# Two-layer recurrent and attention block: how the second layer's attention products are laid out and summed, and how the first layer's mixing is applied

## The chip, the cores and the metric

One Trainium2 chip, one core. The metric is the device time of one execution of the whole program, in microseconds. Three executions of the kernel before took 1197.43 (median), 1195.85 and 1199.42.

## The reference, cut to what matters

The input `x` has 8192 rows (32 sequences of 256 tokens) of 128 features, all float32. Two layers follow each other, each `x = x + s * silu(g)` with `s` and `g` taken from the normalised input.

```python
# first layer, s: each of g, r, k, v from its own mix of a row and the row before it
mix(m, W, b) = (m * x + (1 - m) * x_shift) @ W.T + b
acc = decay * acc + k * v                    # scan over the tokens
out = sigmoid(g) * norm_per_head(r * (acc + u * k * v)) @ Wo.T + bo
# first layer, g: each row goes through two of eight experts
# second layer, s: for every token, the 16 heads attend to one another
scores = einsum('bnhd,bngd->bnhg', q, k) / 8
out = einsum('bnhg,bngd->bnhd', softmax(scores), v) @ Wproj.T + bproj
# second layer, g: eight experts of three matmuls each, two of the eight weights nonzero
```

So the second layer's attention is 16 x 16 per token and head dimension 8: per token 2048 products for the scores and 2048 for the weighted values.

## The kernel before, in words

Work goes in 16 blocks of 512 tokens (`NT`), a block being 4 tiles (`TB`) of 128 tokens. Each engine has its own program (`block.sync`, `gpsimd`, `scalar`, `vector`, `tensor`), executed strictly in order; a wait on a semaphore holds up all that stands behind it on the same engine. The order is written out by hand, and there is no planner. Three stages follow one another: the first layer's recurrent part (`block0`), its experts on rows sorted by class (`tile0`), and, after residual, norms and gate, the second layer (`layer1`).

**First layer, `block0`.** Features lie on partitions. VectorE (DVE) normalises rows (`rows0`), PE transposes them, and ScalarE (ACT) copies them into `xnT`, one column longer than a sequence, so that a shifted view is the row before. For V and K, `project0` makes two products that add up in a bank, one with the weights times m on `xnT` (L1210), one with the weights times (1-m) on the shifted view (L1211). For R and G (`MIXED`), GpSimd (POOL) forms `diff` (`differences`, L457), DVE makes two mixed inputs from it (`mix0`, L910), and PE takes one product each (L1208). Then come `kv0` (L894), the scan and `wkv0` (L900, L902), `rw` (L904), centering on PE (L1186), the sum of squares, inverse root, and the output product. POOL also scatters the normalised rows to memory (`scatter`, L447) and adds a bias (`add_bias`, L451).

**Second layer, `layer1`.** Tokens lie on partitions. Per tile t: PE makes q, k, v in bank 1 or 2 (`qkv1`, L1322), ACT copies k and v to `kvs` (`copy_kv`, L688), DVE multiplies q by k (`product`, L1036), sums over d (`scores`, L1040), takes the maximum per head (`maxima`, L1044) and subtracts it (`less_maxima`, L1055; for t=0 POOL does this, L501). ACT takes the exponentials into `A` (`exps`, L682), DVE their sums (`denominators`, L1059) and reciprocals (`inverses`, L1063). POOL multiplies by v (`weigh_v`, L495), with the key head g outermost in `av`:

```python
a_b = A[t % 2].rearrange("p (h g) -> p g h", h=H).unsqueeze(3).to_broadcast([P, H, H, HD])
v_b = kvs[:, t, :, HD:2 * HD].unsqueeze(2).to_broadcast([P, H, H, HD])
```

The sum over g is a DVE reduction that reads with a step of 128 elements (`sum_av`, L1069) for t = 0, 1, 3, and for t = 2 (`PE_AV`) 16 accumulating products with the identity, two PE instructions each (`sum_heads`, L1345). DVE scales by the reciprocals (`heads_out`, L1076). Per block PE transposes and projects (`heads_T`, `project`), ACT copies half of the result (`copy_sp`), and POOL's `add_x` multiplies, adds the bias (L516), multiplies and adds x (L514, L519, L522).

In between run the eight experts: PE's `hidden1` (L1296, two instructions per matmul) and `out1` (L1186), ACT's `relu_hidden` (L656) and `weigh_expert` (L663), POOL's `add_expert` (L509). Which of these an attention step stands behind is fixed by the four `layer1` functions.

## Time and profile before

| | us |
|---|---|
| median of 3 executions | 1197.43 |
| profiled execution, its own time | 1199.8 |
| span of the profiled execution | 1198.0 |
| PE busy / DVE busy / POOL busy / ACT busy | 991.8 / 989.2 / 688.9 / 641.1 |

The profile is of another execution than the three, 0.2% above their median; 1.8 us of its time lie outside the span. Busy shares are over the whole span, and the stages differ: the recurrent part ends near 228 us, the first layer's experts near 498, and the second layer's blocks begin at 577.

### The profile page before, as it was taken

The numbers are of one execution on the slowest core, as the hardware profiler recorded it, in microseconds if no ns is written. First come the engines' busy times: TensorE is split into PE (matmuls) and PEld (weight loads), VectorE is DVE, ScalarE is ACT, GpSimd is POOL, SyncE is SP. The second block draws the span as 40 slices with busy tenths as digits, with TensorE's granted clock in tenths as the row PEclk, the third lists the DMA queues.
The fourth block names the chain that finished last, engine by engine and source line by source line (L and its number), as shares of the span: only waits on it lengthen the run. The fifth ranks groups of instructions, "written<-read, shape, count | busy, mean of one in ns | idle before, by whom it ended". The sixth has DMA issues, their size and how long they took to land.

```text
span 1198.0 us, 20697 instructions
## 1 busy us (share of the span) xinstructions
PE 991.8 (83%) x5708; PEld 752.6 (63%) x5709; DVE 989.2 (83%) x1511; ACT 641.1 (54%) x1661; POOL 688.9 (58%) x447
## 2 busy tenths in 40 slices
PE   0678778799999999559888888988789887898883
PEld 0345545599999999558455555655556555565552
DVE  7679999566666666593999999999999999999992
ACT  1245555444444444257466666756667566675662
POOL 0365665122222222200468888888888889888885
PEclk9889999899999999855799999998999889988886
DMA  9940000011111111330000000000000000000000
GB/s 252 238 122 22 26 26 18 14 37 35 35 36 34 33 31 35 87 83 1 1 10 2 19 18 18 18 14 5 18 18 18 8 10 18 18 18 4 14 10 18
DMA packets 61247, 43.24 MB, mean 36 GB/s; under 512 B 7177, under 2 KB 54675, under 8 KB 61217
## 3 DMA queue, kind: packets, MB, share of 16 engines
q1 hardware_dynamic: 56864, 34.45, 11.8%
q0 software_dynamic: 4352, 8.43, 2.2%
q8 instruction: 14, 0.23, 0.1%
q14 instruction: 17, 0.13, 0.0%
HBM read 21.03 MB, written 17.90 MB: 32 GB/s over the span
## 4 chain that ended last, share of the span: by engine, by line
DVE 31%; PE 30%; issue 18%; POOL 13%; SPq 3%; DMA 2%; ACT 2%; DVEq 1%; POOLq 1%; ACTq 0%
PE bank L1256 11%; PE bank L1267 11%; DVE work L1036 6%; DVE work L1069 6%; POOL work L495 5%; DVE work L1055 3%; PE bank L1186 2%; POOL wts L519 2%; DMA xs<-work 2%; POOL work L509 2%; POOL wts L516 2%; POOL work L514 2%; DVE work L1040 2%; DVE work L1044 1%; SPq L376 1%
## 5 line engine op out<-in xcount | busy, mean ns | idle before, releaser
L1296 PE MATMUL bank<-work,l_sb 128*128 128x512 f32 x512 | 268.2, 649 | 67.2 <-ACT work L656 67.2
L495 POOL TENSOR_TENSOR work<-work 128x2048 f32<-128x2048 f32 x64 | 260.5, 4071 | 51.4 <-ACT work L682 51.4
L1296 PEld LDWEIGHTS bank<-work,l_sb 128*128 128x128 f32 x512 | 94.7, 203 | 161.3 <-ACT work L656 86.6
L509 POOL TENSOR_TENSOR work<-work 128x512 f32<-128x512 f32 x128 | 166.6, 1301 | 35.2 <-ACT work L663 32.2
L482 POOL DMA_INDIRECT gs<-work x72 | 71.0, 985 | 200.0 <-DVE work L961 195.0
L1186 PEld LDWEIGHTS bank<-l_sb,wts 128*128 128x128 f32 x1024 | 144.4, 206 | 62.1 <-issue 49.1
L1069 DVE TENSOR_REDUCE work<-work 128x128 f32<-128x2048 f32 x48 | 178.3, 3715 | 3.4 <-POOL work L495 3.4
L663 ACT ACTIVATE work<-bank,work 128x128 f32<-128x128 f32 x512 | 146.3, 374 | 30.3 <-PE bank L1186 29.7
L1186 PE MATMUL bank<-l_sb,wts 128*128 128x128 f32 x1024 | 145.6, 289 | 1.3 <-ACT work L663 1.3
L1036 DVE TENSOR_TENSOR work<-bank,work 128x2048 f32<-128x2048 f32 x64 | 146.0, 2281 | 0.3
L1040 DVE TENSOR_REDUCE work<-work 128x256 f32<-128x2048 f32 x64 | 145.5, 2273 | 0.0
L1256 PE MATMUL bank<-work 128*128 128x128 f32 x1152 | 141.5, 277 | 0.0
L1267 PE MATMUL bank<-wts,work 128*128 x1152 | 140.2, 275 | 0.0
L1256 PEld LDWEIGHTS bank<-work 128*128 128x128 f32 x1152 | 135.7, 194 | 0.0
L1267 PEld LDWEIGHTS bank<-wts,work 128*128 128x128 f32 x1152 | 134.2, 192 | 0.0
L609 ACT ACTIVATE work<-bank 128x128 f32<-128x128 f32 x72 | 20.0, 278 | 154.0 <-PE bank L1248 154.0
L656 ACT ACTIVATE work<-bank,cols_sb 128x512 f32<-128x512 f32 x128 | 88.9, 694 | 23.0 <-PE bank L1296 22.8
L682 ACT ACTIVATE work<-work 128x256 f32<-128x256 f32 x64 | 26.7, 417 | 137.1 <-DVE work L1055 119.8
L656 ACT ACTIVATE wts<-bank,cols_sb 128x512 f32<-128x512 f32 x128 | 89.2, 696 | 18.6 <-PE bank L1296 18.6
L951 DVE COPY work<-wts 128x1032 f32 x72 | 50.3, 699 | 48.4 <-issue 47.5
L967 DVE TENSOR_SCALAR work<-bank,work 128x128 f32<-128x128 f32 x288 | 80.8, 344 | 6.3 <-PE bank L1256 4.3
L615 ACT ACTIVATE work<-bank,work 128x128 f32<-128x128 f32 x288 | 81.6, 373 | 1.6 <-PE bank L1256 1.4
(170 smaller groups left out, 1570.7 us busy)
## 6 DMA issues: line engine op xcount, KB each, us to landing
xs<-work SPq DMA_DIRECT2D x8, 580.5 KB, 13.5
work<-xs SPq DMA_DIRECT2D x72, 64.5 KB
x_all<-in_x SPq DMA_DIRECT2D x8, 512.0 KB, 7.3
wts<-gs SPq DMA_DIRECT2D x8, 512.0 KB, 7.2
work<-s_all SPq DMA_DIRECT2D x16, 256.0 KB, 2.4
out<-wts SPq DMA_DIRECT2D x16, 256.0 KB, 2.3
wts<-in_w1b SPq DMA_DIRECT2D x1, 2322.0 KB, 17.6
l_sb<-in_l SPq DMA_DIRECT2D x3, 512.0 KB
```

The lines of the kernel that those rows point to most:

```text
L495: nc.gpsimd.tensor_tensor(av[t % 2].rearrange("p (g h d) -> p g h d", g=H, h=H), a_b, v_b, ALU.mult).then_inc(b_av.sem, 1)
L509: nc.gpsimd.tensor_tensor(y[p], y[p], ysc[e % 2], ALU.add).then_inc(b_ya.sem, 1)
L615: r = av_(hs[b][:, c, :], banks[2 + 2 * b][:, c * P:(c + 1) * P], ACT.Relu, bias=wc[b][:, 0, FF + c:FF + c + 1])
L656: av_((h1s, h2s)[n - 1][e % 2][:, :], banks[4 + k % 2][:, :], ACT.Relu, bias=col((C_LB1, C_LB2)[n - 1] + e)).then_inc(b_hs.sem, 1)
L663: r = av_(ysc[e % 2][:, j * P:(j + 1) * P], banks[6][:, j * P:(j + 1) * P], ACT.Copy, scale=cw[:, tile_of(i, j), e])
L1036: v.tensor_tensor(prod.rearrange("p (h g d) -> p h g d", h=H, g=H), q_b, k_b, ALU.mult).then_inc(b_qk.sem, 1)
L1040: own_at["scores"] = own.add(v.tensor_reduce(S[t % 2], prod.rearrange("p (s d) -> p s d", d=HD), X, ALU.add))
L1069: v.tensor_reduce(red, av[t % 2].rearrange("p (g o) -> p o g", g=H), X, ALU.add).then_inc(b_avr.sem, 1)
L1186: last = mm(dst[:, j * P:(j + 1) * P], src[:, j * P:(j + 1) * P], rhs, start=True, stop=True)
L1256: last = mm(banks[2 + 2 * b + e][:, c * P:(c + 1) * P], wc[b][:, e, c * P:(c + 1) * P], xsT[b], start=True, stop=True)
L1267: last = mm(banks[6 + b][:, 0:P], hs[b][:, n, :], w2x[:, bass.ds(cl + e, 1), c, :], start=(n == 0), stop=(n == 2 * FC - 1))
L1296: mm(banks[4 + k % 2][:, :], l_sb[n - 1][:, e, :], xT[p] if n == 1 else h1s[e % 2], start=True, stop=True).then_inc(b_h.sem, 1)
```

## The change

First layer: `MIXED`, `mix`, `diff`, `differences` and `mix0` are gone. R and G are made like V and K, with two products each that add up in a bank; DVE makes four more scaled copies of the weights before the first block.

Second layer: for t = 1 to 3, `av` has the layout (h, c, g) with the key head innermost and 9 rows c per head: ACT writes the exponentials into row 8, POOL writes its products with v (kept as (d, g) by `copy_kv`) into rows 0 to 7, and one contiguous DVE reduction of 2304 elements gives the sums of the products and the denominators together. The reciprocals and the scaling of these three tiles become one instruction each. Tile 0 keeps the old layout, in `av0`, with its own exponentials and denominators; its sum is the one that PE makes, in bank 0. DVE subtracts the maximum for all four tiles. `mx` and `rden` lie in bank 7. `copy_kv` is two copies. In place of ACT's `copy_sp` and POOL's bias addition, DVE has `half_sp`, which reads bank 3. DVE's order in `layer1` and the place of `sum_heads` in PE's change. The diff, its core:

```diff
-PE_AV = (2,)
-POOL_MAX = (0,)
+HG = HD + 1
+NSUM = TB - 1
 G_, R_, K_, V_ = 0, 1, 2, 3
-MIXED = (R_, G_)
...
-mix = {m: [part(NT) for _ in range(2)] for m in MIXED}
-diff = part(NT)
...
-kvs = lay(part(TB * 2 * P), "p (j h c) -> p j h c", j=TB, h=H)
+ks, vs1 = (lay(part(TB * P), "p (j c) -> p j c", j=TB) for _ in range(2))
...
-av = [part(H * H * HD) for _ in range(2)]
+av = [lay(part(H * HG * H), "p (h c g) -> p h c g", h=H, c=HG) for _ in range(2)]
...
-A = [part(H * H) for _ in range(2)]
-mx = [part(H) for _ in range(2)]
-den, rden = part(TB * H), part(TB * H)
-red = part(P)
+A0, den0, rden0 = part(H * H), part(H), part(H)
+red = lay(part(NSUM * H * HG), "p (j h c) -> p j h c", j=NSUM, h=H)
...
+av0 = wts[:, 6 * NT:6 * NT + H * H * HD]
+mx = [banks[7][:, n * H:(n + 1) * H] for n in range(2)]
+rden = lay(banks[7][:, 2 * H:(2 + NSUM) * H], "p (j h) -> p j h", j=NSUM)
...
-    def differences(n, p, first=False):
-        pool.wait_ge(a_xnT.sem, a_xnT.at(n, 1))
-        if not first:
-            pool.wait_ge(a_mix.sem, a_mix.at(n, 0))
-        nc.gpsimd.tensor_tensor(byseq(diff), xnT[p][:, :, 1:SEQ + 1], xnT[p][:, :, 0:SEQ], ALU.subtract).then_inc(a_d.sem, 1)
...
         for p in (1, 0):
             i = r * 2 + (2 - p)
-            differences(i + 2, p)
             scatter(i + 3, 1 - p)
             add_bias(i - 1)
...
-    def weigh_v(i, t, first):
...
-        s_, n = av_summed((t + 2) % TB)
-        if t >= 2:
-            pool.wait_ge(s_.sem, s_.at(i, n))
-        elif not first:
-            pool.wait_ge(s_.sem, s_.at(i, n - s_.per))
-        a_b = A[t % 2].rearrange("p (h g) -> p g h", h=H).unsqueeze(3).to_broadcast([P, H, H, HD])
-        v_b = kvs[:, t, :, HD:2 * HD].unsqueeze(2).to_broadcast([P, H, H, HD])
-        nc.gpsimd.tensor_tensor(av[t % 2].rearrange("p (g h d) -> p g h d", g=H, h=H), a_b, v_b, ALU.mult).then_inc(b_av.sem, 1)
...
+        if t == 0:
+            if not first:
+                pool.wait_ge(b_avp.sem, b_avp.at(i, 0))
+            a_b = A0.rearrange("p (h g) -> p g h", h=H).unsqueeze(3).to_broadcast([P, H, H, HD])
+            v_b = vs1[:, t, :].rearrange("p (g d) -> p g d", g=H).unsqueeze(2).to_broadcast([P, H, H, HD])
+            nc.gpsimd.tensor_tensor(av0.rearrange("p (g h d) -> p g h d", g=H, h=H), a_b, v_b, ALU.mult).then_inc(b_av.sem, 1)
+        else:
+            a = av_of(p, t)
+            a_b = a[:, :, HD, :].unsqueeze(2).to_broadcast([P, H, HD, H])
+            v_b = vs1[:, t, :].rearrange("p (d g) -> p d g", g=H).unsqueeze(1).to_broadcast([P, H, HD, H])
+            nc.gpsimd.tensor_tensor(a[:, :, 0:HD, :], a_b, v_b, ALU.mult).then_inc(b_av.sem, 1)
...
         pool.wait_ge(b_th.sem, b_th.at(i, 1))
         nc.gpsimd.tensor_tensor(gy, th1, y[p], ALU.mult).then_inc(b_gy.sem, 1)
-        pool.wait_ge(b_sp.sem, b_sp.at(i, 1))
-        nc.gpsimd.tensor_tensor(byt(sp1), byt(sp1), hbp.unsqueeze(1).to_broadcast([P, TB, P]), ALU.add).then_inc(b_sb.sem, 1)
         pool.wait_ge(b_gy.sem, b_gy.at(i, 1))
         pool.wait_ge(b_sb.sem, b_sb.at(i, 1))
...
-    def copy_sp(i):
-        act.wait_ge(b_s.sem, b_s.at(i, 1))
-        act.wait_ge(b_fin.sem, b_fin.at(i, 0))
-        av_(sp1, banks[3][:, :], ACT.Copy, scale=0.5).then_inc(b_sp.sem, 1)
...
-    def exps(i, t):
+    def exps(i, p, t, first):
         act.wait_ge(b_sc.sem, b_sc.at(i, t + 1))
-        av_(A[t % 2], S[t % 2], ACT.Exp, scale=0.125).then_inc(b_a.sem, 1)
+        if t == 0:
+            av_(A0, S[t % 2], ACT.Exp, scale=0.125).then_inc(b_a.sem, 1)
+        else:
+            if t == NSUM or not first:
+                act.wait_ge(b_avr.sem, b_avr.at(i, t - 2))
+            av_(av_of(p, t)[:, :, HD, :], S[t % 2].rearrange("p (h g) -> p h g", h=H), ACT.Exp, scale=0.125).then_inc(b_a.sem, 1)
...
-        av_(kvs[:, t], banks[1 + t % 2][:, 0:3 * P].rearrange("p (h c) -> p h c", h=H)[:, :, HD:3 * HD], ACT.Copy).then_inc(b_kv.sem, 1)
+        qkv = banks[1 + t % 2][:, 0:3 * P].rearrange("p (h c) -> p h c", h=H)
+        v_h = qkv[:, :, 2 * HD:3 * HD]
+        if t == 0:
+            av_(vs1[:, t, :].rearrange("p (h d) -> p h d", h=H), v_h, ACT.Copy)
+        else:
+            av_(vs1[:, t, :].rearrange("p (d h) -> p d h", h=H), v_h.rearrange("p h d -> p d h"), ACT.Copy)
+        av_(ks[:, t, :].rearrange("p (h d) -> p h d", h=H), qkv[:, :, HD:2 * HD], ACT.Copy).then_inc(b_kv.sem, 1)
...
         expert_step(i, p, 4)
-        exps(i, 2)
-        if not first:
-            copy_sp(i - 1)
+        exps(i, p, 2, first)
...
-            if n in MIXED:
-                continue
             v.tensor_scalar(wm[:, n, 0, :], w4_sb[:, n, :], col(C_MIX + n), None, ALU.mult)
             r = v.tensor_scalar(wm[:, n, 1, :], w4_sb[:, n, :], omm[:, n:n + 1], None, ALU.mult)
...
-    def mix0(n, p):
-        dve.wait_ge(a_d.sem, a_d.at(n, 1))
-        for m in MIXED:
-            last = v.scalar_tensor_tensor(byseq(mix[m][p]), byseq(diff), col(C_MIX + m), xnT[p][:, :, 0:SEQ], ALU.mult, ALU.add)
-        last.then_inc(a_mix.sem, 1)
...
         v.scalar_tensor_tensor(oT, th[p], 1.0, banks[7][:, :], ALU.add, ALU.mult).then_inc(a_oT.sem, 1)
-        if left >= 2:
-            dve.wait_ge(a_proj.sem, a_proj.at(i, 4))
-            mix0(i + 2, p)
...
-    mix0(0, 0)
     kv0(0)
     wkv0(0)
     rows0(2, 0, None)
-    mix0(1, 1)
...
-        k_b = kvs[:, t, :, 0:HD].unsqueeze(1).to_broadcast([P, H, H, HD])
+        k_b = ks[:, t, :].rearrange("p (g d) -> p g d", g=H).unsqueeze(1).to_broadcast([P, H, H, HD])
...
-        r = v.tensor_reduce(mx[t % 2], S[t % 2].rearrange("p (h g) -> p h g", h=H), X, ALU.max)
-        if t in POOL_MAX:
-            r.then_inc(b_mx.sem, 1)
-        else:
-            own_at["maxima"] = own.add(r)
+        own_at["maxima"] = own.add(v.tensor_reduce(mx[t % 2], S[t % 2].rearrange("p (h g) -> p h g", h=H), X, ALU.max))
...
     def less_maxima(i, t):
-        if t in POOL_MAX:
-            return
...
-    def denominators(i, t):
-        dve.wait_ge(b_a.sem, b_a.at(i, t + 1))
-        own_at["den"] = own.add(v.tensor_reduce(den[:, t * H:(t + 1) * H], A[t % 2].rearrange("p (h g) -> p h g", h=H), X, ALU.add))
...
+        dve.wait_ge(b_a.sem, b_a.at(i, 1))
+        own_at["den"] = own.add(v.tensor_reduce(den0, A0.rearrange("p (h g) -> p h g", h=H), X, ALU.add))
...
+        own_at["rden0"] = own.add(v.reciprocal(rden0, den0))
...
+    def heads_out0(i):
+        dve.wait_ge(b_avp.sem, b_avp.at(i, 1))
+        dve.wait_ge(dve_own, own_at["rden0"])
+        v.tensor_tensor(o1[:, 0:P].rearrange("p (h d) -> p h d", d=HD), banks[0][:, 0:P].rearrange("p (h d) -> p h d", d=HD),
+                        rden0.unsqueeze(2).to_broadcast([P, H, HD]), ALU.mult).then_inc(b_of.sem, 1)
+    def sum_av(i, p, t, first=False):
+        dve.wait_ge(b_av.sem, b_av.at(i, t + 1))
+        if t == 1 and not first:
+            dve.wait_ge(b_of.sem, b_of.at(i, 0))
+        v.tensor_reduce(red[:, t - 1], av_of(p, t), X, ALU.add).then_inc(b_avr.sem, 1)
+    def inverses(i):
+        dve.wait_ge(b_avr.sem, b_avr.at(i, NSUM))
+        own_at["rden"] = own.add(v.reciprocal(rden, red[:, :, :, HD]))
+    def heads_out(i):
+        dve.wait_ge(dve_own, own_at["rden"])
+        v.tensor_tensor(o1[:, P:TB * P].rearrange("p (j h d) -> p j h d", h=H, d=HD), red[:, :, :, 0:HD],
+                        rden.unsqueeze(3).to_broadcast([P, NSUM, H, HD]), ALU.mult).then_inc(b_of.sem, 1)
+    def half_sp(i):
+        dve.wait_ge(b_s.sem, b_s.at(i, 1))
+        dve.wait_ge(b_fin.sem, b_fin.at(i, 0))
+        v.scalar_tensor_tensor(byt(sp1), byt(banks[3][:, :]), 0.5, hbp.unsqueeze(1).to_broadcast([P, TB, P]),
+                               ALU.mult, ALU.add).then_inc(b_sb.sem, 1)
...
+    def layer1(i, p, first=False):
+        if not first:
+            sum_av(i - 1, 1 - p, 2)
         product(i, 0)
-        if not first:
-            heads_out(i - 1, 2)
-            denominators(i - 1, 3)
         scores(i, 0)
-        if not first:
-            inverses(i - 1, 3)
         maxima(i, 0)
         less_maxima(i, 0)
         if not first:
-            sum_av(i - 1, 3)
+            sum_av(i - 1, 1 - p, 3)
         product(i, 1)
         if not first:
-            heads_out(i - 1, 3)
-        denominators(i, 0)
+            inverses(i - 1)
         scores(i, 1)
-        inverses(i, 0)
+        if not first:
+            heads_out(i - 1)
         maxima(i, 1)
         less_maxima(i, 1)
-        if not first:
-            dve.wait_ge(b_oTp.sem, b_oTp.at(i - 1, 1))
-        sum_av(i, 0)
         product(i, 2)
-        heads_out(i, 0)
-        denominators(i, 1)
+        denominators0(i)
         scores(i, 2)
-        inverses(i, 1)
+        inverses0(i)
         maxima(i, 2)
         less_maxima(i, 2)
-        sum_av(i, 1)
+        sum_av(i, p, 1, first)
         product(i, 3)
-        heads_out(i, 1)
-        denominators(i, 2)
         scores(i, 3)
-        inverses(i, 2)
+        if not first:
+            half_sp(i - 1)
+            dve.wait_ge(b_oTp.sem, b_oTp.at(i - 1, 1))
+        heads_out0(i)
         maxima(i, 3)
         less_maxima(i, 3)
     route()
     layer1(0, 0, first=True)
     with dve.Fori(0, (NB - 2) // 2) as r:
-        own.enter(r, 2 * (4 * TB - len(POOL_MAX)))
+        own.enter(r, 2 * (2 * TB + 3))
         layer1(r * 2 + 1, 1)
         layer1(r * 2 + 2, 0)
     own.leave((NB - 2) // 2)
-    layer1(NB - 1, 1, last=True)
-    sum_av(NB - 1, 2)
-    denominators(NB - 1, 3)
-    dve.wait_ge(dve_own, own_at["rden"])
-    heads_out(NB - 1, 2)
-    inverses(NB - 1, 3)
-    sum_av(NB - 1, 3)
-    dve.wait_ge(dve_own, own_at["rden"])
-    heads_out(NB - 1, 3)
+    layer1(NB - 1, 1)
+    sum_av(NB - 1, 1, 2)
+    sum_av(NB - 1, 1, 3)
+    inverses(NB - 1)
+    heads_out(NB - 1)
+    half_sp(NB - 1)
...
-            if m in MIXED:
-                pe.wait_ge(a_mix.sem, a_mix.at(n, 1))
-                mm(dst, w4_sb[:, m, :], byseq(mix[m][p]), start=True, stop=True).then_inc(a_proj.sem, 1)
-            else:
-                mm(dst, wm[:, m, 0, :], xnT[p][:, :, 1:SEQ + 1], start=True, stop=False)
-                mm(dst, wm[:, m, 1, :], xnT[p][:, :, 0:SEQ], start=False, stop=True).then_inc(a_proj.sem, 1)
+            mm(dst, wm[:, m, 0, :], xnT[p][:, :, 1:SEQ + 1], start=True, stop=False)
+            mm(dst, wm[:, m, 1, :], xnT[p][:, :, 0:SEQ], start=False, stop=True).then_inc(a_proj.sem, 1)
...
+    def sum_heads(i, first=False):
+        pe.wait_ge(b_av.sem, b_av.at(i, 1))
+        if not first:
+            pe.wait_ge(b_oT.sem, b_oT.at(i, 0))
         for g in range(H):
-            last = mm(banks[7][:, t * P:(t + 1) * P], ident[:, :], av[t % 2][:, g * P:(g + 1) * P], start=(g == 0), stop=(g == H - 1))
+            last = mm(banks[0][:, 0:P], ident[:, :], av0[:, g * P:(g + 1) * P], start=(g == 0), stop=(g == H - 1))
...
-    def weights_T(p, loads):
+    def weights_T(i, p, loads, first):
         pe.wait_ge(b_cld[p], loads * 16)
+        if not first:
+            pe.wait_ge(b_sb.sem, b_sb.at(i - 2, 1))
...
         qkv1(i, p, 1, first)
         expert_step(i, p, 0, first)
-        if not first:
-            sum_heads(i - 1, 3)
         hidden_step(i, p, 1)
-        weights_T(p, loads)
+        weights_T(i, p, loads, first)
         out1(i, 0)
         qkv1(i, p, 2)
         biases(i)
         expert_step(i, p, 2)
         if not first:
             heads_T(i - 1)
-        sum_heads(i, 0, first)
         expert_step(i, p, 3)
         qkv1(i, p, 3)
+        sum_heads(i, first)
         expert_step(i, p, 4)
-        sum_heads(i, 1)
         if not first:
             project(i - 1)
         expert_step(i, p, 5)
         if not last:
             qkv1(i + 1, 1 - p, 0, loads=loads + p)
         expert_step(i, p, 6)
-        sum_heads(i, 2)
         expert_step(i, p, 7, last=last)
     pe.wait_ge(wb_in, WB_ALL)
@@ -1405,7 +1359,6 @@
         layer1(r * 2 + 2, 0, r + 2)
```

## Rows read from the trace of the kernel before

**Rows 1.** The page: busy time, share of the span and instructions of each engine.

```profile
PE 991.8 (83%) x5708; PEld 752.6 (63%) x5709; DVE 989.2 (83%) x1511; ACT 641.1 (54%) x1661; POOL 688.9 (58%) x447
```

**Rows 2.** Busy time by stretch, with TensorE's granted clock: recurrent part; thirteen second-layer blocks.

```profile
78.92:198.00 119.08, 98.10 (x396) 61.20 (x396) 112.28 (x188) 65.84 (x99) 72.16 (x68) 0.92 0.08 25
...
646.45:1132.77 486.32, 424.34 (x2082) 282.75 (x2081) 473.51 (x391) 319.00 (x806) 416.49 (x221) 0.94 0.05 15
```

**Rows 3.** Order of time, DVE: a block's first product, in blocks 0 and 1.

```profile
576.98 2.29 DVE L1036 TENSOR_TENSOR work<-bank,work 128x2048 f32<-128x2048 f32 x1
...
609.73 2.28 DVE L1036 TENSOR_TENSOR work<-bank,work 128x2048 f32<-128x2048 f32 x1
```

**Rows 4.** Groups by form, 646.45 to 1132.77 us: busy, mean ns of one | idle before.

```profile
L495 POOL TENSOR_TENSOR work<-work 128x2048 f32<-128x2048 f32 x52 | 211.7, 4070 | 39.9 <-ACT work L682 39.9
L1069 DVE TENSOR_REDUCE work<-work 128x128 f32<-128x2048 f32 x39 | 145.0, 3717 | 0.0
L509 POOL TENSOR_TENSOR work<-work 128x512 f32<-128x512 f32 x104 | 135.3, 1301 | 26.5 <-ACT work L663 24.1
...
L1040 DVE TENSOR_REDUCE work<-work 128x256 f32<-128x2048 f32 x52 | 118.2, 2272 | 0.0
...
L1055 DVE TENSOR_TENSOR work<-work 128x256 f32<-128x256 f32 x40 | 40.8, 1019 | 1.4
...
L1076 DVE TENSOR_TENSOR work<-work 128x128 f32<-128x128 f32 x39 | 21.6, 553 | 0.0
L1059 DVE TENSOR_REDUCE work<-work 128x16 f32<-128x256 f32 x52 | 21.3, 410 | 11.2 <-ACT work L682 11.2
...
L501 POOL TENSOR_TENSOR work<-work 128x256 f32<-128x256 f32 x13 | 8.6, 659 | 0.0
...
L1076 DVE TENSOR_TENSOR work<-bank,work 128x128 f32<-128x128 f32 x13 | 3.6, 278 | 0.0
```

**Rows 5.** One line's instructions: DVE L1055, durations in ns (min/median/max).

```profile
L1055 DVE TENSOR_TENSOR work<-work x48: 424/426/2006, 587.2 to 1169.5; 128x256 f32<-128x256 f32 x48
```

**Rows 6.** Order of time, DVE and POOL: start, duration in us.

```profile
721.33 4.07 POOL L495 TENSOR_TENSOR work<-work 128x2048 f32<-128x2048 f32 x1 [1.29 <-ACT work L682]
...
733.87 4.07 POOL L495 TENSOR_TENSOR work<-work 128x2048 f32<-128x2048 f32 x1
...
722.84 0.28 DVE L1076 TENSOR_TENSOR work<-bank,work 128x128 f32<-128x128 f32 x1
...
736.26 1.97 DVE L1055 TENSOR_TENSOR work<-work 128x256 f32<-128x256 f32 x1
```

**Rows 7.** Who waited for whom, 646.45 to 1132.77 us: total, times, longest.

```profile
ACT work L682 <- DVE work L1055: 100.1, 39, 4.9
```

**Rows 8.** Order of time, PE, one second-layer block.

```profile
717.43 3.81 PE L1345 MATMUL bank<-work,ident 128*128 128x128 f32 x32
721.07 1.88 PE L1296 MATMUL bank<-work,l_sb 128*128 128x512 f32 x4
722.79 1.05 PE L1186 MATMUL bank<-l_sb,wts 128*128 128x128 f32 x8
723.68 0.81 PE L1322 MATMUL bank<-wqkv_sb,work 128*128 128x384 f32 x2
```

**Rows 9.** Order of time, recurrent part: DVE, then PE.

```profile
78.92 0.75 DVE L904 SCALAR_TENSOR_TENSOR work<-bank,cols_sb,work 128x512 f32<-128x512 f32 x1
...
113.17 2.49 DVE L910 SCALAR_TENSOR_TENSOR work<-work,cols_sb 128x512 f32<-128x512 f32 x2
...
197.60 0.75 DVE L904 SCALAR_TENSOR_TENSOR work<-bank,cols_sb,work 128x512 f32<-128x512 f32 x1
...
112.71 1.16 PE L1186 MATMUL bank<-center,work 128*128 128x128 f32 x8 [1.22 <-DVE work L904]
...
118.03 1.88 PE L1208 MATMUL bank<-work,w_sb 128*128 128x512 f32 x4
119.75 1.04 PE L1181 MATMUL bank<-ident,work 128*128 128x128 f32 x8
```

More of the change, by code:

```diff
@@ L346, in byseq, with av_of @@
             return ap.rearrange("p (b t) -> p b t", b=NSEQ)
-        def av_summed(t):
-            pe = [u for u in range(TB) if u in PE_AV]
-            no = [u for u in range(TB) if u not in PE_AV]
-            return (b_avp, pe.index(t) + 1) if t in pe else (b_avr, no.index(t) + 1)
+        def av_of(p, t):
+            return av[(p + t - 1) % 2]
         block = ctx.enter_context(nc.Block())
@@ L434, in _ @@
             pool.sem_inc(b_gy.sem, 1)
+            pool.sem_inc(b_sb.sem, 1)
             pool.sem_inc(out_done, 16)
@@ L462, in _ @@
             scatter(0, 2)
-            differences(1, 1)
             scatter(1, 3)
             scatter(2, 0)
-            differences(2, 0)
             scatter(3, 1)
@@ L470, in _ @@
                     i = r * 2 + (2 - p)
-                    differences(i + 2, p)
                     scatter(i + 3, 1 - p)
                     add_bias(i - 1)
-            differences(NB - 1, 1)
             for n in range(NB - 4, NB):
@@ L725, in layer1 @@
                 weigh_expert(i, p, 0)
-                exps(i, 0)
+                exps(i, p, 0, first)
                 start_y(i, p, first)
@@ L732, in layer1 @@
                     copy_oT(i - 1)
-                exps(i, 1)
+                exps(i, p, 1, first)
                 expert_step(i, p, 3)
@@ L743, in layer1 @@
                 expert_step(i, p, 6)
-                exps(i, 3)
+                exps(i, p, 3, first)
                 expert_step(i, p, 7, last=last)
@@ L1062, in inverses, with inverses0 @@
+            def inverses0(i):
                 dve.wait_ge(dve_own, own_at["den"])
[L1063 to L1077 removed]
+                own_at["rden0"] = own.add(v.reciprocal(rden0, den0))
```

50 lines of the change are left out of this document (9 added, 41 removed).

## The prediction

> **What bounds the kernel now.** The page's busy times come first [rows 1]. PE and DVE are level at 83% of the span, and that average misleads: it runs over stages with different limits. The windows by stretch separate them [rows 2]. In the thirteen second-layer blocks DVE is busy 473.5 of 486.3 us (97%), POOL 416.5 (86%), PE 424.3 (87%); one block takes 486.3/13 = 37.4 us. In the recurrent part DVE is busy 112.3 of 119.1 us. So DVE sets the end of both stages that the change touches; the experts of the first layer, in between, are untouched.
>
> The groups by form then say what fills DVE [rows 4]. Two reductions of 2048 elements stand there: L1040 reads contiguously and takes 2.27 us, L1069 reads with a step of 128 elements and takes 3.72. Two small operations have means far above what their size asks: L1055 has 1.02 where its median is 0.43 [rows 5], and L1076 has 0.55 where the same operation with one operand in a bank has 0.28 [rows 4]. The order of time shows why [rows 6]: L1055 at 736.26 took 1.97 and ended as POOL's L495 of 733.87 did, while L1076 with a bank operand at 722.84 took 0.28 in the middle of POOL's L495 of 721.33. A DVE operation with both inputs in SBUF stands still while POOL computes; one with a bank operand does not. The list of waits shows who pays: ACT's exponentials wait 100.1 us for L1055, 39 times [rows 7].
>
> **Second layer, DVE, per block.** Removed: three strided sums of 3.72 become contiguous ones of 2304 elements, by L1040's rate 2.27 x 2304/2048 = 2.55, so 3.5 saved (upper end for the new sum: L1069's rate, 4.18, with no saving and 1.4 lost; the access is L1040's, so I take that). Stalls of L1055, 3 x (1.02 - 0.43) = 1.8, and of L1076, 3 x (0.55 - 0.28) = 0.8, go, since `mx` and `rden` lie in a bank. Three denominators at 0.41, of which 0.33 is not overlapped: 1.0. The wait of L1059 for ACT, 11.2/13 = 0.9, goes since tile 0's denominator now stands behind a product. Merged reciprocals and scalings: 0.2. Together 8.2. Added: one more subtraction of 0.35, `half_sp` at 0.67 (it has the form and size of L904, 0.75 less overlap [rows 9]), and about 0.25 where `scores` now follows its product with nothing between: 1.3. So DVE needs 37.4 - 6.9 = 30.5.
>
> **POOL.** It was busy 416.5/13 = 32.0; the subtraction of 0.66 [rows 4] and one 512-element addition of 1.24 go: 30.1. The unknown is the new product. The row of the old one, with as many elements, says 4.07; L509's rate per element (1.27 for 512) would say 5.1; nothing excludes a gain, down to DVE's ratio of contiguous to strided, 4.07 x 2.27/3.72 = 2.5. I take 4.07 as the nearest. The Trainium skill, "GPSIMD Engine Reference", section 3.1 on per-element cost, calls a product of two tensor inputs bound by the one read port and gives 4.50 us for 2048 elements; by that figure POOL would need 1.3 more per block, the chain below 0.65 more, and the whole would come to 1116.
>
> **PE.** An expert step is 1.72 + 0.89 = 2.6, a sum over heads 3.65, a q,k,v product 0.65 (starts to starts) [rows 8]. Eight steps, one sum, four such products and some 2.9 of transposes, biases and projection (24 small products and 8 transposes at the 0.11 of L1186 there) make 30 at full clock; at the granted 0.94 [rows 2] 32. PE's sum moves from tile 2 to tile 0 at no cost. ACT loses one copy of 512 elements and makes four copies two; its 319/13 = 24.5 [rows 2] leaves that covered, up to 6 us per block.
>
> So three engines end near 30 to 32, and what closes the loop between them decides. The longest chain that I find goes over two blocks: POOL's product for tile 1 (4.05); DVE from its sum to the next block's subtraction for tile 1 (24.9 of the 30.5); exponential 0.45; two expert steps, q,k,v and the sum over heads, 9.9 on PE and ACT; exponential 0.45; POOL from tile 2's product to the next tile 1, 23.7. That is 63.4, or 31.7 per block. Before, 1.0 per block is lost beside such sums (37.4 - 473.5/13); I add 0.8 and take 32.5.
>
> The blocks: fifteen at 37.4 - 32.5 = 4.9 give 73. Block 0 took 32.75 [rows 3]; it saves a sum's share and DVE's scalings but waits for POOL, 2.5. The last block's sums fall beside POOL's last product, 2.5, and at the end of the chain two POOL additions go, 2.5. Second layer: 80.5.
>
> **First layer.** Per block `mix0` goes (2.49, of which 1.0 is stall by POOL's addition [rows 9]) and POOL's `differences`. Eleven blocks took 197.60 - 78.92 = 118.7, 10.8 each. Without 2.4, DVE would run into its wait for the sum of squares, 1.0 later than the reduction could start, so 9.4 to 9.6. PE issued its block from 112.71 to 120.7, 8.0, and gets two products of 512 more, 1.72 (start of L1208 to start of L1181): 9.7 at full clock. PE thus takes DVE's place; 9.8 with hand-over, 1.0 x 11 = 11 saved. Its gaps before the centering product vanish, so I take the clock at full; at the 0.92 of this stretch [rows 2] it is 10.5, and 3 saved. The four scaled weights (about 1.1) lie beside the input transfers, ahead of the first scatter; if that cover were gone, they cost 1.1. The removed differences stood once between scatters in the fill: nothing, or a gain.
>
> Sum: 80.5 + 11 = 91.5. The profiled execution took 1199.8, so 1108; the median of the runs is 2.4 below it, and by it the forecast is 1106.
>
> **What else could happen.**
>
> *POOL becomes the bound.* Its product writes rows of 128 with a gap of 16 and now fetches a new element of both inputs each time. At L509's rate, 5.1, POOL needs 30.1 + 3.1 = 33.2 and its waits 0.5 more: 33.7, 18 us more in all, 1124. For it: the product is the one operation with no row of its own form. Against: the old one with broadcast inputs is the fastest per element of POOL's in rows 4.
>
> *Coupling eats the gain.* Three engines in fixed order at 30 to 32 leave no slack; `half_sp` stands ahead of tile 3's subtraction on DVE and waits for the projection, which on PE stands behind the sum over heads and an expert step; behind it wait tile 3's exponential and ACT's queue. I find it ready 2.7 ahead of DVE. PE also clocks lower after each gap. At 34.5 per block: 2.0 x 15 more, and the first layer's clock at 0.92, 8 more: 1144.
>
> *Better than forecast.* DVE's own 30.5 plus the 0.5 that even a covered queue loses, 31.0: 1083.
>
> *The stalls stay.* If the port were held whatever the operands, 2.6 per block would return: 1145. The row at 722.84 speaks against it. 
>
> *Slower than before.* The one mechanism is POOL's product paying for its new pattern: with w for each of three products POOL needs 30.1 + 3(w - 4.07). The first layer and the ends give 16 or so, so the whole turns slower above 38.6 per block, at w = 6.9, that is 3.4 ns per element. The slowest rate in rows 4 is 2.6 (L501), but DVE's strided sum pays 1.6 times. At twice the old price, 8.1, a block takes 42.3 and the whole 1255.
>
> **Chances.** Forecast 0.45 (own range 1092 to 1120), better 0.17, POOL bound 0.15, coupling 0.13, stalls stay 0.03, partial mixtures ending within 0.3% 0.03, slower 0.04. The range takes in the better case and most of the coupling one: 1080 to 1140. Within 0.3% (3.6 us) is about what a measurement of this kernel can't tell from no change. Faster: 0.93, same 0.03, slower 0.04.
>
> **What would show it.** Second-layer block: about 32.5 from one block's first product to the next. The new sum at 2.5 to 2.6 on DVE; L1055's and L1076's successors with maxima near their medians; the new POOL product at 4.1. DVE busy near 30.5 per block and no longer alone at the top. Recurrent part: 9.8 per block, PE without gaps at a granted clock near 1.0. The forecast is wrong if the product takes over 5 us, if PE waits in each block lower its clock below 0.9, or if the contiguous sum stays above 3 us.

## Result, and the profile after

The kernel before took 1198.29 us (1195.85 to 1199.42, 4 runs), the changed one 1133.38 (1128.53 to 1139.48, 4 runs): ratio 0.9463, 95% interval 0.9412 to 0.9515, 65 us less. The profiled execution took 1131.4 with a span of 1129.6, against 1198.0 before.

The page of the changed kernel, first its busy times (they answer to [rows 1]), then its groups: busy time, mean ns of one | idle time just before them.

```profile
PE 978.5 (87%) x5772; PEld 747.7 (66%) x5773; DVE 857.9 (76%) x1403; ACT 648.7 (57%) x1709; POOL 655.6 (58%) x399
...
L479 POOL TENSOR_TENSOR work<-work 128x2048 f32<-128x2048 f32 x48 | 217.1, 4522 | 0.7 <-ACT work L655 0.7
...
L1033 DVE TENSOR_REDUCE work<-work 128x144 f32<-128x2304 f32 x48 | 122.4, 2550 | 56.1 <-POOL work L479 55.9
...
L1143 PE MATMUL bank<-ident,work 128*128 128x128 f32 x256 | 52.1, 351 | 95.6 <-DVE work L1042 49.8
...
L474 POOL TENSOR_TENSOR wts<-work 128x2048 f32<-128x2048 f32 x16 | 65.2, 4074 | 84.9 <-ACT work L651 84.9
```

DVE fell from 83% to 76%. L1033 is the contiguous sum, 2.55 us where the strided one took 3.72 [rows 4]. L479 is POOL's product in the new layout, 4.52 us; L474, tile 0's, whose output keeps the old order, still takes 4.07. Two waits are new or have grown from a few us: DVE sits 56 us before L1033 until POOL's product, and PE sits 50 us before its transposes (L1143) until DVE's scaling of the heads (L1042).

The windows of the changed kernel, recurrent part, then the same thirteen blocks as in [rows 2] (us, busy time and count of PE, PEld, DVE, ACT, POOL; granted clock of TensorE as a share of 2.4 GHz, DMA share, GB/s).

```profile
78.02:190.00 111.98, 111.14 (x459) 66.62 (x460) 85.06 (x167) 68.36 (x102) 59.57 (x57) 0.97 0.08 27
...
627.69:1071.77 444.08, 407.22 (x2082) 278.32 (x2081) 395.73 (x327) 325.07 (x846) 405.78 (x196) 0.97 0.05 16
```

In the recurrent part PE is busy 111.1 of 112.0 us: it has taken DVE's place. In the second layer a block takes 444.08/13 = 34.2 us, and no engine fills it: DVE 30.4, PE 31.3, POOL 31.2. Before, DVE filled 36.4 of 37.4.

From the order of time of both kernels, the 68.4 us of the span split as follows (a block is counted from its first product on DVE to the next one's).

| stretch | before | after | won | forecast |
| --- | --- | --- | --- | --- |
| start to the second layer's first product | 576.98 | 565.69 | 11.3 | 11 |
| block 0 | 32.75 | 29.03 | 3.7 | 2.5 |
| blocks 1 to 14 | 14 x 37.36 | 14 x 34.08 | 46.0 | 68.6 |
| block 15 to the end | 65.23 | 57.83 | 7.4 | 9.9 |

The shortfall sits in the steady block: 34.1 us instead of 32.5. Block 0 is no firm row: in the other trace of the same kernel (the first run below) it took 32.4 us, not 29.0, while its other blocks agree.

Who waited for whom in the changed kernel, 640 to 1080 us: total, times, longest.

```profile
ACT work L624 <- PE bank L1254: 54.5, 35, 3.5
...
DVE work L1033 <- POOL work L479: 45.0, 22, 2.8
...
PE bank L1143 <- DVE work L1042: 36.9, 13, 3.3
POOL work L487 <- ACT work L631: 31.6, 13, 3.5
```

These form a ring: PE waits for DVE, ACT for PE, POOL for ACT, DVE for POOL. Thirteen times in thirteen blocks PE waits some 2.8 us at `heads_T`. PE's queue has expert step 3, a q,k,v product, the sum over heads and expert step 4 behind those transposes. My theory for the first group of runs (A in the expectations) was that such a loop, closed once in two blocks, sets the pace and that PE's wait is part of it. The rivals: the wait at `heads_T` is itself the lost time (A'); or POOL, with its dearer product, is full and sets the pace alone (B). The loop of one block (C) was read only afterwards, from the trace of the run with shorter products.

### The profile page after: what moved, and what is told of

Its sections match the earlier page's. It is cut to its first block, busy times and chain, and to the rows that moved or that the text cites. A ratio compares the mean times of both kernels' runs of the same rounds, so it can differ in the third digit from the quotient of the medians.

```text
span 1129.6 us, 20668 instructions
## 1 busy us (share of the span) xinstructions
PE 978.5 (87%) x5772; PEld 747.7 (66%) x5773; DVE 857.9 (76%) x1403; ACT 648.7 (57%) x1709; POOL 655.6 (58%) x399
## 4 chain that ended last, share of the span: by engine, by line
PE 49%; DVE 20%; issue 13%; POOL 11%; DMA 2%; ACT 2%; SPq 1%; POOLq 0%; DVEq 0%; ACTq 0%
PE bank L1214 12%; PE bank L1225 11%; POOL work L479 6%; DVE work L998 5%; PE bank L1148 5%; PE bank L1254 5%; PE bank L1168 4%; PE bank L1169 4%; PE bank L1301 4%; DVE work L1033 3%; POOL work L487 3%; DVE work L1002 3%; PE bank L1143 3%; DVE st_all L757 1%; PE bank L1285 1%
## 5 line engine op out<-in xcount | busy, mean ns | idle before, releaser
L1254 PE MATMUL bank<-work,l_sb 128*128 128x512 f32 x512 | 253.7, 619 | 0.0
L479 POOL TENSOR_TENSOR work<-work 128x2048 f32<-128x2048 f32 x48 | 217.1, 4522 | 0.7 <-ACT work L655 0.7
L631 ACT ACTIVATE work<-bank,work 128x128 f32<-128x128 f32 x512 | 146.4, 369 | 45.6 <-PE bank L1148 30.8
L1148 PEld LDWEIGHTS bank<-l_sb,wts 128*128 128x128 f32 x1024 | 133.8, 193 | 56.6 <-issue 49.1
L1033 DVE TENSOR_REDUCE work<-work 128x144 f32<-128x2304 f32 x48 | 122.4, 2550 | 56.1 <-POOL work L479 55.9
L1148 PE MATMUL bank<-l_sb,wts 128*128 128x128 f32 x1024 | 136.0, 276 | 1.8 <-ACT work L631 1.8
L1143 PE MATMUL bank<-ident,work 128*128 128x128 f32 x256 | 52.1, 351 | 95.6 <-DVE work L1042 49.8
L474 POOL TENSOR_TENSOR wts<-work 128x2048 f32<-128x2048 f32 x16 | 65.2, 4074 | 84.9 <-ACT work L651 84.9
L1143 PEld LDWEIGHTS bank<-ident,work 128*128 128x128 f32 x256 | 39.6, 185 | 110.3 <-DVE work L1042 52.9
L439 POOL DMA_INDIRECT xs<-work x56 | 55.3, 987 | 56.3 <-DVE work L861 42.9
```

Source lines behind the costliest of these rows:

```text
L479: nc.gpsimd.tensor_tensor(a[:, :, 0:HD, :], a_b, v_b, ALU.mult).then_inc(b_av.sem, 1)
L631: r = av_(ysc[e % 2][:, j * P:(j + 1) * P], banks[6][:, j * P:(j + 1) * P], ACT.Copy, scale=cw[:, tile_of(i, j), e])
L1033: v.tensor_reduce(red[:, t - 1], av_of(p, t), X, ALU.add).then_inc(b_avr.sem, 1)
L1143: last = nc.tensor.transpose(banks[dst][:, j * P:(j + 1) * P], src[:, j, :], ident[:, :])
L1148: last = mm(dst[:, j * P:(j + 1) * P], src[:, j * P:(j + 1) * P], rhs, start=True, stop=True)
L1254: mm(banks[4 + k % 2][:, :], l_sb[n - 1][:, e, :], xT[p] if n == 1 else h1s[e % 2], start=True, stop=True).then_inc(b_h.sem, 1)
```

## Experiments

Ratios are to the kernel before on the same chip. The runs came in three groups of four, each group on its own chip: first the changed kernel again, transposes late, sum behind step 4 and shorter products; then the scaling ahead of the scores, the two further shifts and the one without the bank; then the remaining four. The order below is by what they tell. Between groups only the ratios are compared.

**The changed kernel again**, for comparison.

> The changed kernel, unedited, so that the others have it on the same chip. Every theory: about 1131, 34.1 us per second-layer block from one block's first product to the next.

1138.65 us, ratio 0.9473 (0.9458 to 0.9489); 34.3 us per block.

**Transposes late.** On PE `heads_T` goes behind expert step 3 and the q,k,v product, and ACT's copy of their result behind its own expert step.

```diff
-                    copy_oT(i - 1)
                 exps(i, p, 1, first)
                 expert_step(i, p, 3)
                 copy_kv(i, 3, first)
+                if not first:
+                    copy_oT(i - 1)
...
-                if not first:
-                    heads_T(i - 1)
                 expert_step(i, p, 3)
                 qkv1(i, p, 3)
+                if not first:
+                    heads_T(i - 1)
                 sum_heads(i, first)
```

> Only the place of the heads' transposes and their copy: behind expert step 3 and the next q,k,v product, just ahead of the sum over heads, which now waits for the copy. Theory A: PE's wait of 2.8 us per block for the scaled heads goes, but the exponentials of tile 1, 0.8 us later on DVE, hold ACT and so the same loop, and the sum waits some 0.7 for the copy: 0 to 1 us per block, 0 to 14 us in all. Theory A' (the wait itself is lost time): 2.8 us per block, 39 us. Theory B: no change.

1184.1 us, ratio 0.9849 (0.9832 to 0.9867): 45 us worse than the changed kernel, where every theory expected a gain or no change. PE no longer waits for the scaling, but the sum over heads shares its bank with the transposes and waits for ACT's copy. Order of time, PE, of this kernel:

```profile
871.86 0.60 PE L1144 MATMUL bank<-ident,work 128*128 128x128 f32 x4
876.39 6.52 PE L1302 MATMUL bank<-wts,ident 128*128 128x128 f32 x32 [3.93 <-ACT work L675]
```

Its windows before that wait and of the sum (the granted clock is the number behind POOL's count):

```profile
865.00:871.80 6.80, 6.46 (x30) 3.83 (x29) 6.77 (x8) 5.05 (x13) 6.51 (x4) 1.00 0.25 80
876.39:882.70 6.31, 6.31 (x32) 6.31 (x33) 3.47 (x5) 0.00 (x0) 4.71 (x2) 0.55 0.00 0
```

The sum took 6.52 us instead of 3.73, at a granted clock of 0.55, near the lower of the two levels (1.2 of 2.4 GHz). The wait of 3.9 us was thus followed by another 2.8 us lost at the lower clock. A wait was exchanged for a longer one, so this run did not test the removal of the first.

**Sum behind expert step 4.**

```diff
-                sum_heads(i, first)
                 expert_step(i, p, 4)
+                sum_heads(i, first)
```

> Only PE's order: the sum over heads of tile 0 (3.65 us) stands behind expert step 4 instead of ahead of it. Theory A (a loop over two blocks sets the pace: POOL's product for tile 1, DVE up to the scaling of the heads, PE's transposes, expert steps 3 and 4, POOL's additions and products): 3.65 us leave a loop that is run once in two blocks, so up to 1.8 us per block, 32.3, and 25 us in all, unless POOL's own 31.4 stops it sooner. Theory B (POOL is full and sets the pace alone): no change, within 3 us.

1130.06 us, ratio 0.9418 (0.9391 to 0.9446): 8.6 us better than the changed kernel, a third of theory A's 25 and more than B's 3. The swap takes 3.57 us out of the supposed loop in front of POOL; blocks alternate between 31.8 and 36.2 us, mean 33.9, and PE's wait for the scaling goes up to 4.0. The sum's place matters a little, but is not the cause. That another loop then closes at nearly the same length, with PE's wait still in it, is my reading; no run separates it.

**Shorter POOL products.** From block 1 on POOL multiplies 14 of the 16 heads in tiles 1 to 3; two heads' products are left out.

```diff
+                    n = H if first else H - 2
...
-                    nc.gpsimd.tensor_tensor(a[:, :, 0:HD, :], a_b, v_b, ALU.mult).then_inc(b_av.sem, 1)
+                    nc.gpsimd.tensor_tensor(a[:, 0:n, 0:HD, :], a_b, v_b, ALU.mult).then_inc(b_av.sem, 1)
```

> From the second block on POOL multiplies only 14 of 16 heads for tiles 1 to 3 (the other two heads of those tiles keep the first block's products, so this part of the computation is left out): 0.55 us less for each of three products per block. Theory A: three of them lie in the loop of two blocks, 0.8 us per block, 12 us in all. Theory B (POOL full): 1.65 us per block, 24 us. If neither, nothing.

1133.8 us, ratio 0.9438 (0.9422 to 0.9454): 5 us better, where A expected 12 and B 24. The product fell from 4.52 to 3.99, three per block, so 1.6 us less work for POOL, and the block lost 0.35 (34.29 to 33.94). POOL is not the pace; of the three only tile 2's product lies on the loop below. Eleven blocks in a row of this kernel take 34.1 us each, so its loop can be read off. Order of time of the version with shorter products, PE, POOL and DVE:

```profile
783.05 0.65 PE L1144 MATMUL bank<-ident,work 128*128 128x128 f32 x4 [2.12 <-DVE work L1043]
783.54 2.92 PE L1255 MATMUL bank<-work,l_sb 128*128 128x512 f32 x4
786.26 1.73 PE L1149 MATMUL bank<-l_sb,wts 128*128 128x128 f32 x8
...
788.47 3.73 PE L1302 MATMUL bank<-wts,ident 128*128 128x128 f32 x32
792.04 1.88 PE L1255 MATMUL bank<-work,l_sb 128*128 128x512 f32 x4
793.75 1.05 PE L1149 MATMUL bank<-l_sb,wts 128*128 128x128 f32 x8
...
796.23 1.27 POOL L488 TENSOR_TENSOR work<-work 128x512 f32<-128x512 f32 x1 [3.73 <-ACT work L632]
797.46 3.99 POOL L480 TENSOR_TENSOR work<-work 128x1792 f32<-128x1792 f32 x1
...
801.48 2.55 DVE L1034 TENSOR_REDUCE work<-work 128x144 f32<-128x2304 f32 x1 [1.42 <-POOL work L480]
...
816.56 0.54 DVE L1043 TENSOR_TENSOR work<-work,bank 128x384 f32<-128x384 f32 x1
...
817.15 0.66 PE L1144 MATMUL bank<-ident,work 128*128 128x128 f32 x4 [2.13 <-DVE work L1043]
...
1021.74 0.66 PE L1144 MATMUL bank<-ident,work 128*128 128x128 f32 x4 [2.12 <-DVE work L1043]
1022.23 1.88 PE L1255 MATMUL bank<-work,l_sb 128*128 128x512 f32 x4
...
1054.33 0.66 PE L1144 MATMUL bank<-ident,work 128*128 128x128 f32 x4 [2.29 <-DVE work L1043]
```

From start to start: transposes 0.49, expert step 3 4.28, q,k,v product 0.65, sum over heads 3.57, expert step 4 with ACT's weighting 4.19, POOL's addition 1.23, its product 4.02, then DVE from the sum of tile 2 to the end of the scaling 15.6: 34.1 together, the block. From the start of tile 2's sum to the end of the scaling DVE has no idle time. Expert step 4 takes PE 2.61 at full clock; step 3, just after the wait, took 4.28, at a granted clock of 0.60. In the last lines the same wait of 2.12 was not followed by a low clock (1.88, not 2.9, for the step's first product), and that block took 1054.33 - 1021.74 = 32.6. The next one, also at full clock, took 32.5. So in this kernel the low clock goes with 1.5 us of the block.

The changed kernel shows both kinds in order of time:

```profile
674.70 0.54 DVE L1042 TENSOR_TENSOR work<-work,bank 128x384 f32<-128x384 f32 x1
...
675.29 0.66 PE L1143 MATMUL bank<-ident,work 128*128 128x128 f32 x4 [2.68 <-DVE work L1042]
675.79 1.88 PE L1254 MATMUL bank<-work,l_sb 128*128 128x512 f32 x4
...
708.70 1.12 PE L1143 MATMUL bank<-ident,work 128*128 128x128 f32 x4 [3.10 <-DVE work L1042]
709.60 3.12 PE L1254 MATMUL bank<-work,l_sb 128*128 128x512 f32 x4
```

Of its fifteen waits at `heads_T`, nine are followed by a step at half clock (2.8 to 3.1 us for that product), six, every third or so, by one at full (1.88). The low clock is worth less here than in the kernel above: from block 2 on, blocks with a step at full clock took 33.4 to 33.6 us, the others 34.3 to 34.6. So it goes with about 1.0 us of a block that has it, some 0.6 on average, and even at full clock a block stays 1 us above the 32.5 of the forecast.

**Scaling ahead of the scores.** If that loop is the cause, the scaling is what to advance: on DVE it goes ahead of the 2.28 us reduction of tile 1's scores. Nothing is computed otherwise.

```diff
                     inverses(i - 1)
-                scores(i, 1)
-                if not first:
                     heads_out(i - 1)
+                scores(i, 1)
```

> Only DVE's order: the scaling of the heads follows the reciprocals at once, ahead of the scores of tile 1, so it ends 2.2 us earlier, and what stands behind it 0.1 later. Theory C (a loop of one block sets the pace: scaling, PE's transposes, expert step 3 at the low clock that PE's wait leaves, q,k,v, sum over heads, expert step 4, POOL's addition and product for tile 2, DVE's sum of it and on to the next scaling): 2.2 us and some 1.5 us of low clock leave that loop, but a second one through the exponentials of tile 1 (0.8 us behind the old scaling) stays: 0.5 to 1 us per block, 33.3, 7 to 14 us in all. Theory D (PE's wait is a symptom, and POOL's work of 31.4 us with its queueing is the pace): no change.

1109.32 us (1107.1 to 1112.88), ratio 0.9241 (0.9218 to 0.9264), against 0.9473 of the changed kernel. Window of thirteen blocks of this version:

```profile
626.69:1049.51 422.82, 399.23 (x2084) 271.46 (x2084) 398.58 (x326) 321.15 (x849) 408.07 (x197) 1.00 0.05 17
```

Its waits, 640 to 1080 us:

```profile
PE bank L1142 <- DVE work L1042: 22.3, 13, 2.2
DVE work L1033 <- POOL work L479: 20.4, 15, 2.5
```

A block takes 32.5 us, exactly the forecast for the change itself. PE's wait fell from 36.9 to 22.3, DVE's from 45.0 to 20.4, and the granted clock rose from 0.97 to 1.00. Moving one 0.55 us instruction by 2.3 us shortened the block by 1.66: the loop through the scaling is what held the block up. Theory D, no change, is refuted. Theory C is right in kind and too small in size: it expected 0.5 to 1 us per block and 7 to 14 in all, and the ratios differ by 28 us, because it counted on a second loop, through the exponentials of tile 1, to hold the rest back. How much of the 1.66 is the shorter path and how much the regained clock (after 14 of 15 waits the first product now runs in 1.88 us, before after 6 of 15) no run separates.

**Two further shifts on top.** The exponentials of tile 1 behind expert step 3 on ACT; and that together with the sum over heads behind expert step 4 on PE.

```diff
-                exps(i, p, 1, first)
                 expert_step(i, p, 3)
+                exps(i, p, 1, first)
...
-                sum_heads(i, first)
                 expert_step(i, p, 4)
+                sum_heads(i, first)
```

> The same, and on ACT the exponentials of tile 1 stand behind expert step 3. Theory C: now neither loop holds; what is left is DVE at 30.5, PE at 30.1 and POOL at 31.4 per block with their hand-overs: 31.5 to 32.3 per block, 25 to 35 us less than the changed kernel in all; PE's wait for the scaling under 0.5 us per block, its granted clock 0.98 or more. Theory D: no change, or slower, since POOL's product for tile 1 gets its input later.

> The same, and PE's sum over heads behind expert step 4. Theory C: 3.6 us of slack more in a loop that no longer holds: within 5 us of the run before this one. Theory D: as the swap alone, 8 us less than the changed kernel.

1114.68 (0.9276, 0.9254 to 0.9298) and 1110.53 (0.9238, 0.9212 to 0.9264). The exponentials' shift brings nothing. The intervals of the ratios overlap (0.9276 against 0.9241), but all four times of this kernel, 1113.0 to 1116.8 us, lie above the four of the scaling alone on the same chip, 1107.1 to 1112.9, so it is if anything 5 us slower. It is 24 us under the changed kernel where theory C expected 25 to 35, and PE still waits 1.9 us per block for the scaling, not under 0.5: the second loop that C named was not what remained. With the sum's shift the ratio is again that of the scaling alone, within the 5 us that C allowed.

**Without the bank.** The changed kernel with the maxima and the reciprocals in SBUF.

```diff
+        mx = [part(H) for _ in range(2)]
+        rden = lay(part(NSUM * H), "p (j h) -> p j h", j=NSUM)
...
-        mx = [banks[7][:, n * H:(n + 1) * H] for n in range(2)]
-        rden = lay(banks[7][:, 2 * H:(2 + NSUM) * H], "p (j h) -> p j h", j=NSUM)
```

> The changed kernel with the maxima and the reciprocals in SBUF instead of bank 7. If DVE's stalls behind POOL come back and lie on the path: two of the four subtractions and the scaling can meet a POOL product, about 1.3 us each as before; the loop of theory C holds two subtractions and the scaling: 1 to 3 us per block, 15 to 40 us in all. If DVE's slack (2.8 us of waiting per block) takes them up: within 5 us.

1188.57 us, ratio 0.9892 (0.9873 to 0.991): nearly all that the change wins in the second layer is gone, some 50 us, more than the 15 to 40 expected. Groups of this kernel by form, 640 to 1080 us:

```profile
L1011 DVE TENSOR_TENSOR work<-work 128x256 f32<-128x256 f32 x47 | 79.3, 1687 | 1.6
L1042 DVE TENSOR_TENSOR work<-work 128x384 f32<-128x384 f32 x12 | 31.1, 2592 | 0.0
```

Its window of thirteen blocks:

```profile
631.30:1119.42 488.12, 416.89 (x2081) 282.95 (x2080) 484.99 (x326) 324.88 (x847) 417.85 (x196) 0.91 0.05 15
```

Two rows in order of time, POOL and DVE:

```profile
886.99 4.51 POOL L479 TENSOR_TENSOR work<-work 128x2048 f32<-128x2048 f32 x1
...
887.89 3.90 DVE L1011 TENSOR_TENSOR work<-work 128x256 f32<-128x256 f32 x1
```

The subtraction at 887.89 needs 0.42 us of its own and ended 0.3 us after POOL's product (887.89 + 3.90 = 891.8; 886.99 + 4.51 = 891.5): it stood still while that product ran. Per block the four subtractions and the scaling take 4 x 1.69 + 2.59 = 9.3 us, with the bank 4 x 0.42 + 0.54 = 2.2. DVE is busy 485.0 of 488.1 us: it alone sets the pace again.

**Bank only**, in the kernel before: maxima of tiles 1 to 3, reciprocals of tiles 0, 1 and 3 in bank 7, TensorE's sum moved to bank 0.

```diff
+        mx = [mx0] + [banks[7][:, n * H:(n + 1) * H] for n in range(3)]
+        rden = [banks[7][:, (3 + t) * H:(4 + t) * H] for t in range(TB)]
+        rden[2] = rden2
...
+                if not first:
+                    pe.wait_ge(b_oT.sem, b_oT.at(i, 0))
...
-                    last = mm(banks[7][:, t * P:(t + 1) * P], ident[:, :], av[t % 2][:, g * P:(g + 1) * P], start=(g == 0), stop=(g == H - 1))
+                    last = mm(banks[0][:, 0:P], ident[:, :], av[t % 2][:, g * P:(g + 1) * P], start=(g == 0), stop=(g == H - 1))
```

> Only the bank part, put into the kernel before: the maxima of t = 1 to 3 and the reciprocals of t = 0, 1 and 3 lie in PSUM's bank 7, everything else as it was (layout, denominators, first layer). For that TensorE's sum of t = 2 goes to bank 0 and waits there for the copy of the transposed heads. Theory (the stalls lie on VectorE's path): the subtraction falls from 1.03 us to about 0.42 (3 per block) and the scaling of t = 0, 1 and 3 from 0.54 to about 0.28, so 2.6 us per block at most and 16 blocks: 42 us, 1160 us, ratio 0.965. Rival: what the new layout makes dearer or cheaper is what counts, and VectorE's stalls are covered by its waits for ScalarE (10.3 us in 12 blocks in the trace of before, so 0.9 per block) and for the products: then under 15 us are won, ratio over 0.985. If the ratio is over 1, TensorE's new wait for the copy costs more than the stalls.

1185.57 us, ratio 0.9859 (0.9836 to 0.9881): 16 us, not 42, so the rival, at the edge of what it allowed. Its groups by form, 640 to 1080 us:

```profile
L1058 DVE TENSOR_TENSOR work<-work,bank 128x256 f32<-128x256 f32 x36 | 15.2, 421 | 1.2
...
L1079 DVE TENSOR_TENSOR work<-work,bank 128x128 f32<-128x128 f32 x37 | 10.2, 277 | 0.0
```

Its waits in the same stretch:

```profile
DVE work L1072 <- POOL work L498: 16.3, 12, 1.4
DVE work L1062 <- ACT work L685: 13.0, 12, 1.8
```

The stalls went in full (1.03 to 0.42, 0.54 to 0.28) and the block fell only from 37.4 to 36.5: DVE's busy time fell by 2.5 us per block and 1.6 of that came back as idle time, part of it a new wait for POOL's product. In order to free tile 2's sum, TensorE got a wait for ACT's copy here; in the profile PE never waits there for ACT, so it cost nothing visible.

**First layer only**, in the kernel before: `mix0` and `differences` go, their weights are folded.

```diff
-MIXED = (R_, G_)
+MIXED = ()
...
-                if left >= 2:
-                    dve.wait_ge(a_proj.sem, a_proj.at(i, 4))
-                    mix0(i + 2, p)
```

> Only the first layer's part, put into the kernel before: mixing folded into products, the second layer as before. Theory: the span up to the second layer's start falls by the 11.3 us that the two traces show and nothing changes behind it: 1190.5 us, ratio 0.9907. Rival: the earlier and denser start changes how the second layer's first blocks run (clock, POOL's queue), and the gain is off by more than 3 us either way.

1189.77 us, ratio 0.9895 (0.9874 to 0.9915): 11.7 us, and 37.4 us per second-layer block as before. Folding is worth what was forecast and independent of the rest.

**Scaling first.** Reciprocals and scaling directly behind the last sum.

```diff
                     sum_av(i - 1, 1 - p, 3)
-                product(i, 1)
                 if not first:
                     inverses(i - 1)
-                scores(i, 1)
-                if not first:
                     heads_out(i - 1)
+                product(i, 1)
+                scores(i, 1)
```

> The changed kernel with the reciprocals and the scaling of t = 1 to 3 directly behind the last sum, ahead of the product of t = 1 (4.6 us earlier than in the changed kernel, 2.3 earlier than in the version that measured 0.9241). TensorE waited there still 1.4 and 2.2 us per block. Theory: the wait of TensorE's transposes goes to nearly zero, and the one-block loop is shorter by it; but VectorE is now busy 29.5 to 30 of the 32.4 us of a block, so no more than 2 us per block can come: 1082 to 1100 us, ratio 0.90 to 0.915. Rival: by now the loop through POOL's products sets the pace, and the product of t = 1, which is put 1.0 us back, delays the exponentials of t = 1 and with them POOL: 1105 to 1118 us, ratio 0.92 to 0.93.

1099.4 us (1098.28 to 1100.8), ratio 0.9149 (0.9129 to 0.9168). Window of thirteen blocks:

```profile
627.26:1041.29 414.03, 400.05 (x2081) 268.50 (x2080) 400.94 (x326) 318.44 (x847) 406.33 (x196) 1.00 0.06 17
```

Its waits from 640 to 1080 us:

```profile
PE bank L1142 <- DVE work L1042: 5.8, 1, 5.8
...
DVE work L1033 <- POOL work L479: 11.0, 15, 3.0
```

PE waits for the scaling once in this stretch, not thirteen times, and that once, at 1079.80, is behind the last block. A block takes 31.85 us, of which PE, DVE and POOL are busy 30.8, 30.8 and 31.3. The theory holds, at the upper end of its 1082 to 1100 us. This version beats both kernels, and there is at most 0.6 us per block between it and POOL's own work.

**Shorter products and the scaling ahead of the scores.** The same two heads left out, on top of the 0.9241 version; the edit is the two shown above together (line numbers shift by one).

> The version with the scaling ahead of the scores (0.9241), and POOL's products of t = 1 to 3 made for 14 of 16 heads from the second block on (so the output is not the reference's): 0.5 us less each, 1.5 per block on POOL. In the changed kernel this was worth 5 us in all. Theory: with TensorE's wait shortened, VectorE's waits for POOL's products (20.4 us in 13.6 blocks, 1.5 per block) are the next thing on the path, and most of 0.5 to 1.5 us per block comes back: 1087 to 1101 us, ratio 0.905 to 0.917. Rival: the loop through VectorE and TensorE still binds and POOL has slack: 1104 to 1110 us, ratio over 0.919.

1108.09 us, ratio 0.9218 (0.9199 to 0.9237), no different from 0.9241 (0.9218 to 0.9264): the rival. In thirteen blocks POOL is busy 386.8 of 420.0 us and a block takes 32.3 instead of 32.5. POOL's work went down by 1.6 us per block and the block by 0.2. So POOL is still not the pace here; with the scaling only half advanced the loop through DVE and PE binds, as the run with the scaling first shows from the other side.

## Why the prediction held, and where it failed

Forecast 1106 in a range of 1080 to 1140; measured 1133.4. The sign and the range held, and 65 of the 91.5 us came. The block of 32.5 us did not: the range held because it was drawn wide enough for most of a rival that was given 0.13.

- **DVE's own work**, forecast 30.5 us per block: measured 395.73/13 = 30.4. Each part is as forecast: the new sum 2.55; no subtraction over 0.42; the wait of the denominators for ACT gone.
- **The stalls.** That a bank operand frees DVE from POOL is shown by the run without the bank. What I mis-sized is what it is worth. I put 2.6 us per block on it, from the stalls of before. The new order of DVE's work would have stalled for 7.1 us per block: 1.27 in each of four subtractions, 2.06 in the merged scaling. The contiguous sum, with one input, did not stall (2.54 to 2.56 in all 48 instances of that run). The whole change without the bank gives nothing over the first layer's part alone (0.9892 and 0.9895), the bank alone in the kernel before 0.9859; added, they would give 0.975, and together they give 0.9473. The parts cannot be added.
- **POOL's product.** I took 4.07; it takes 4.52. The Trainium skill, "GPSIMD Engine Reference", section 3.1, gives 4.50 for an addition of 2048 elements of two tensors, and for this layout the trace agrees. With it the forecast would have been the 1116 that the prediction names. POOL's work is 31.2 per block, not 30.1. By the two runs with shorter products 1.6 us per block of such work is worth 0.2 to 0.35, so this is under 5 us of the 26.5 missing.
- **PE**, forecast 30 at full clock, 32 at 0.94: 31.3 at 0.97.
- **First layer**, forecast 9.8 per block and 11 us: 9.5 and 11.3 by the traces, 11.7 by the separate run.
- **The step that failed** is "The longest chain that I find goes over two blocks", with 31.7 and 0.8 on top. There is a longer one over one block, 34.1. It has three links that mine lacked. `heads_T` waits for the scaling and holds back expert steps 3 and 4 behind it on PE's queue. On DVE the scaling stood behind a product and a reduction of the next block, which it does not need. And PE's wait is followed in nine blocks of fifteen by a stretch at about half clock, which goes with 1.0 us of such a block (1.5 in the version with shorter products, where expert step 3 took 1.7 longer). Advancing the scaling by 2.3 us brought the block to the 32.5 of the forecast, and by 4.6 us to 31.85. I had looked for waits at `half_sp`; in the steady blocks it has none.
- The rival **coupling eats the gain** named 34.5 us per block and 1144, with a chance of 0.13. Its size per block was nearly right (34.1); its place was not (`half_sp`), nor the low clock in the first layer (0.97, not 0.92). That PE clocks lower after each gap is too strong: in six blocks of fifteen it did not.
